# Moving the mean and variance of three layer norms from VectorE to GpSimd in a graph network kernel, with a new stage order

## The chip, the cores and the metric

The kernel runs on one core of a Trainium2 chip. The metric is the device time of one execution in microseconds (us). Five engines work side by side, each through its own instructions in order: TensorE (PE; its weight loads are PEld), VectorE (DVE), ScalarE (ACT), GpSimd (POOL) and SyncE (SP, which issues the DMAs). They wait for one another through semaphores.

## The reference

The input is x of 16 graphs x 512 nodes x 128 features and one 512 x 512 adjacency. Four layers follow one another, each with a residual and a layer norm without gain or bias:

```python
def _layernorm(x, axis=-1, eps=1e-05):
    m = jnp.mean(x, axis=axis, keepdims=True)
    v = jnp.var(x, axis=axis, keepdims=True)
    return (x - m) / jnp.sqrt(v + eps)
...
x = _layernorm(x + _L0_gnn_ref(...))   # gated recurrent unit over the graph, 5 steps
x = _layernorm(x + _L1_gnn_ref(...))   # graph attention: masked row softmax, elu
x = _layernorm(x + _L2_gnn_ref(...))   # Chebyshev convolution, powers of adj
x = _layernorm(x + _L3_gnn_ref(...))   # edge scores normalised over all pairs, column softmax
```

The change concerns the last three norms, called 1, 2 and 3 in the code (the first is norm 0), and the shift that keeps the row softmax of the second layer from overflowing.

## The kernel before

A graph's 512 nodes lie on 128 partitions in NT = 4 tiles. The first layer runs as a loop over groups of 4 graphs and takes the first 550 us or so; the change doesn't touch it apart from an access pattern. The rest of the program is a software pipeline over the 16 graphs: `ticks` writes out tick after tick, and in each tick an engine goes through a fixed list of stages, each stage on the graph `t - lag`. The lists, one for each engine, stand at the end of the engine's block and are the whole schedule: a stage further down in the list is issued later, whatever is ready.

A norm on VectorE is `row_stats` (four bn_stats, L807: six numbers for each row, which are count, mean and squared deviations of the even elements, then the same of the odd ones), then `row_moments` (four bn_aggr, L815, then one instruction that adds epsilon, L820 or L822). GpSimd's `root` raises the result to the power -1/2 (L1085), and `normalise` on VectorE applies mean and factor to the four tiles (L847). For norm 3 ScalarE applies them instead (L623), with the product `-mean * rstd` that VectorE makes in `centres` (L833). `moments_of` is `row_stats` and `row_moments` together. GpSimd also makes the low part of a split number (`x2_low`, L1095, 128x512, read by TensorE's `once`), and the factor of the pair scores (`pair_root`, L1090).

Around these, VectorE's stages in a tick are: `scores` (L944, four masked row maxima from PSUM), `shifts` (L954 to L959), `probabilities` (L965), `scaled_rows`, `elu_relu` and `elu_residual` (L977, L983, L998), `pair_terms` (L1023), `pair_spread`, `pair_variance`, `column_terms` (L1032), `edge_scores` (L1039), `leaky` (L1054), `column_inverse` (L1059) and `sigmoid_residual` (L1064). ScalarE makes the exponentials of the edges (`edge_exp`, L696), copies (L559, among them `x2_high`, the high part that `x2_low` waits for), `shares` (yN, L702) and the last norm's output. TensorE's `gather` waits for `shares`, and `once` stands behind `gather`.

Of the kernel before, what the change touches and what calls it, by code (L numbers as in the profile page):

```python
# [52 lines left out]
def build(nc, x_nat, x_tr, adj_nat, adj_tr, keep_pack, temp_pack, out):  # L53
# [7 lines left out]
    with ExitStack() as ctx:  # L61
# [3 lines left out]
        def sem(name):  # L65
            return ctx.enter_context(nc.semaphore(name))
# [74 lines left out]
        centre = {i: sb(f"centre{i}", [NT]) for i in BY_SCALAR}  # L141
        row_max, s_max, s_leak, shift = (sb(n, [NT]) for n in ("row_max", "s_max", "s_leak", "shift"))
        bias_1, bias_s, row_sum, row_inv = (sb(n, [NT]) for n in ("bias_1", "bias_s", "row_sum", "row_inv"))
# [14 lines left out]
        def sems(names):  # L158
# [22 lines left out]

        norm_done, norm_chain, var_ready, rstd_ready = (
            [sem(f"{n}{i}") for i in range(4)] for n in ("norm_done", "norm_chain", "var_ready", "rstd_ready"))
        centre_ready = {i: sem(f"centre_ready{i}") for i in BY_SCALAR}
# [133 lines left out]
        def _(pe):  # L318
# [230 lines left out]

            ticks(pe, ((twice, 4), (prob_turn_3, 2), (project, 1), (attend, 2, 0), (near_row, 1),  # L550
                   (gather, 5), (once, 3), (pair_means, 4), (x2_turn, 3), (attend, 2, 1),
                   (pair_sums, 4), (pair_row, 4), (attend, 2, 2), (attend, 2, 3),
                   (adj_square, 1), (x1_turn, 0), (weigh, 3), (prob_turns, 1), (prob_turn_2, 1)))


        @block.scalar
        def _(act):
# [147 lines left out]
            def sigmoid(b):  # L705
# [3 lines left out]

            ticks(act, ((line_exps, 1, 1), (u_cols, 3), (x2_cols, 3), (line_exps, 1, 2), (line_exps, 1, 3),  # L710
                   (normed, 4, 0), (normed, 4, 1), (elu_exp, 2), (normed, 4, 2), (x1_cols, 0),
                   (normed, 4, 3), (g_rows, 3), (prob_cols, 1, 0), (prob_cols, 1, 1),
                   (prob_cols, 1, 2), (edge_exp, 4, 0), (edge_exp, 4, 1), (edge_exp, 4, 2),
                   (edge_exp, 4, 3), (prob_cols, 1, 3), (projected, 0), (shares, 4),
                   (x2_high, 2), (normalise, 5, 3), (adj2_rows, 1), (sigmoid, 4),
                   (line_exps, 0, 0)))


        @block.vector
        def _(dve):  # L720
# [89 lines left out]
            def row_moments(b, i):  # L810
                wait(dve, norm_chain[i], 2 * b + 1)
                if not isinstance(b, int):
                    carry(0)
                for t in range(NT):
                    last = nc.vector.bn_aggr(moments[i][:, t, :], stats[i][:, t, :])  # L815
                last.then_inc(norm_chain[i], 1)
                wait(dve, norm_chain[i], 2 * b + 2)
                spread = moments[i][:, :, 1]
                if i == 2:
                    done = ts(var_eps[i][:, :], spread, LN_EPS, 0.25, ALU.add, ALU.mult)  # L820
                else:
# [13 lines left out]

            def normalise(b, i, half=None):

                src, dst = ln_source(b, i), (tile_of(one(b)), tile_of(x2N), tile_of(of_graph(x3N)))[i]
                wait(dve, rstd_ready[i], b + 1)
                if i == 1:  # L840
                    wait(dve, x2_turned, b)
                    wait(dve, x2_lo_ready, b)
                if i == 2:
                    wait(dve, x4pre_ready, b)
                    wait(dve, shares_ready, b - 1)
                for t in range(NT) if half is None else (2 * half, 2 * half + 1):
# [214 lines left out]
            def sigmoid_residual(b):  # L1061
# [3 lines left out]

            ticks(dve, ((last_group, 1, 1), (pair_terms, 4, 0), (pair_terms, 4, 1), (probabilities, 1, 0),
                   (last_group, 1, 2), (sigmoid_residual, 5), (pair_spread, 4),
                   (probabilities, 1, 1), (pair_variance, 4), (moments_of, 5, 3),
                   (column_terms, 4), (last_group, 1, 3), (probabilities, 1, 2),
                   (scaled_rows, 2), (edge_scores, 4, 0), (probabilities, 1, 3),  # L1070
                   (edge_scores, 4, 1), (last_group, 1, 4), (last_group, 2, 6), (elu_relu, 2),
                   (edge_scores, 4, 2), (last_group, 1, 5), (elu_residual, 2),
                   (edge_scores, 4, 3), (leaky, 4, 0), (column_shifts, 4), (leaky, 4, 1),
                   (leaky, 4, 2), (row_inverse, 1), (last_group, 0, 0), (leaky, 4, 3),
                   (moments_of, 2, 1), (column_inverse, 4), (centres, 5, 3), (moments_of, 3, 2),
                   (normalise, 2, 1), (scores, 0), (normalise, 3, 2), (shifts, 0)))


        @block.gpsimd
        def _(pool):  # L1080
            pool.wait_ge(x4pre_ready, 1)

            def root(b, i):
                wait(pool, var_ready[i], b + 1)
                nc.gpsimd.tensor_tensor(rstd[i][:, :], var_eps[i][:, :], minus_half[:, :],  # L1085
                    ALU.pow).then_inc(rstd_ready[i], 1)

# [61 lines left out]
```

## Time and profile before

| | |
|---|---|
| time, median of 3 runs | 976.82 us (975.95 to 977.62) |
| the profiled execution: own time | 973.92 us |
| its span in the profile | 972.1 us |
| busy share of the span | PE 94%, PEld 81%, DVE 86%, ACT 69%, POOL 10% |
| mean granted TensorE clock | 0.98 of full |
| instructions | DVE 2523, POOL 100 |

The page's shares are means over a recurrent part and a pipelined part that differ; what the change is worth has to be read in the pipelined part, which ends at 972.1 us. Times below are in us from the start of the span unless they are durations.

### The profile page before, as it was taken

How to read it: one execution, taken by the hardware profiler on the slowest of the kernel's cores; microseconds unless marked ns; L12 is line 12 of the kernel's file. 1: busy time of each engine (PE TensorE's matmuls, PEld its weight loads, DVE VectorE, ACT ScalarE, POOL GpSimd, SP SyncE). 2: the span in 40 equal slices, each digit the busy share in tenths (PEclk: the TensorE clock that was granted, in tenths of full speed). 3: DMA queues.
4: the chain of work that ended last, by engine and by line, in shares of the span. 5: the costliest groups of instructions: out<-in, count | busy, mean ns of one | idle time of the engine just before them, and what ended most of it. 6: DMA issues, size and time to landing. Idle time of an engine off the chain costs nothing.

```text
span 972.1 us, 16285 instructions
## 1 busy us (share of the span) xinstructions
PE 909.5 (94%) x5206; PEld 783.6 (81%) x5206; DVE 837.0 (86%) x2523; ACT 671.9 (69%) x1239; POOL 95.5 (10%) x100
## 2 busy tenths in 40 slices
PE   4999999999999999999999698899999999999872
PEld 3888888888888888888888458799999999999762
DVE  5788888888898888888888676999999999999873
ACT  3666666666666666666666366788888888888654
POOL 0000000000000000000000001222222222222210
PEclk9999999999999999999999799999999999999996
DMA  9000001000010000010000000000000000000000
GB/s 350 1 0 0 0 12 33 0 1 0 0 32 11 0 0 0 22 33 1 0 0 0 11 12 22 13 1 34 33 23 24 23 24 23 24 23 12 12 23 22
DMA packets 8551, 20.74 MB, mean 21 GB/s; under 512 B 944, under 2 KB 944, under 8 KB 7984
## 3 DMA queue, kind: packets, MB, share of 16 engines
q1 hardware_dynamic: 8496, 20.06, 5.6%
q8 instruction: 28, 0.46, 0.2%
q14 instruction: 27, 0.22, 0.1%
HBM read 11.67 MB, written 4.19 MB: 16 GB/s over the span
## 4 chain that ended last, share of the span: by engine, by line
PE 59%; DVE 31%; issue 5%; ACT 4%; DMA 1%; POOL 0%; POOLq 0%; SPq 0%; ACTq 0%; DVEq 0%
PE bank L330 8%; PE bank L333 8%; PE bank L331 8%; PE bank L362 6%; PE bank L364 6%; PE bank L363 6%; PE bank L338 4%; PE bank L325 4%; PE bank L323 4%; PE bank L324 4%; DVE edge L1054 3%; DVE stats L807 3%; DVE state L965 3%; DVE state L944 3%; DVE edge L1039 3%
## 5 line engine op out<-in xcount | busy, mean ns | idle before, releaser
L330 PE MATMUL bank<-adjT_hi,hN 128*128 128x512 f32 x384 | 152.0, 396 | 14.6 <-DVE adjT_lo L726 9.9
L331 PE MATMUL bank<-adjT_lo,hN 128*128 128x512 f32 x384 | 150.3, 391 | 0.0
L1085 POOL TENSOR_TENSOR rstd<-var_eps,minus_half 128x4 f32<-128x4 f32 x64 | 66.0, 1032 | 758.9 <-DVE var_eps L822 738.2
L588 ACT ACTIVATE work<-bank,bias_r 128x512 f32<-128x512 f32 x80 | 55.2, 690 | 109.3 <-PE bank L364 109.3
L333 PE MATMUL bank<-adjT_hi,hN 128*128 128x512 f32 x384 | 103.0, 390 | 0.0
L330 PEld LDWEIGHTS bank<-adjT_hi,hN 128*128 128x128 f32 x384 | 72.7, 189 | 29.6 <-issue 15.0
L559 ACT ACTIVATE mT_hi<-bank 128x512 fp32r<-128x512 f32 x80 | 47.9, 599 | 55.9 <-PE bank L333 55.9
L331 PEld LDWEIGHTS bank<-adjT_lo,hN 128*128 128x128 f32 x384 | 72.7, 189 | 14.7
L333 PEld LDWEIGHTS bank<-adjT_hi,hN 128*128 128x128 f32 x384 | 72.1, 188 | 15.2
L546 PE MATMUL bank<-yN,edge 128*128 128x128 f32 x512 | 63.2, 283 | 20.5 <-ACT yN L702 20.4
L546 PEld LDWEIGHTS bank<-yN,edge 128*128 128x128 f32 x512 | 60.2, 197 | 24.2 <-ACT yN L702 24.2
L912 DVE TENSOR_TENSOR work<-work,state 128x512 f32<-128x512 f32 x80 | 55.4, 692 | 27.8 <-ACT work L597 27.8
L362 PE MATMUL bank<-mT_hi,w_hi 128*128 128x512 f32 x160 | 69.5, 434 | 0.0
L726 DVE TENSOR_TENSOR hN<-bank,hN 128x512 fp32r<-128x512 f32 x64 | 44.3, 691 | 27.8 <-ACT hN L559 27.8
L475 PE MATMUL bank<-gatN,work 128*128 128x128 f32 x512 | 65.5, 277 | 0.8 <-ACT work L559 0.8
L559 ACT ACTIVATE parts<-work 128x512 fp32r<-128x512 f32 x80 | 50.6, 633 | 20.2 <-DVE work L903 20.2
L364 PE MATMUL bank<-mT_lo,w_hi 128*128 128x512 f32 x160 | 63.1, 394 | 0.0
L363 PE MATMUL bank<-mT_hi,w_lo 128*128 128x512 f32 x160 | 62.9, 393 | 0.0
L726 DVE TENSOR_TENSOR parts<-work,parts 128x512 fp32r<-128x512 f32 x80 | 55.4, 692 | 8.4 <-ACT parts L559 0.7
L515 PE MATMUL bank<-gN,adj2T 128*128 128x128 f32 x512 | 60.0, 275 | 2.5 <-ACT gN L559 2.5
L475 PEld LDWEIGHTS bank<-gatN,work 128*128 128x128 f32 x512 | 60.7, 192 | 1.1 <-ACT work L559 1.1
L515 PEld LDWEIGHTS bank<-gN,adj2T 128*128 128x128 f32 x512 | 58.4, 192 | 3.3 <-ACT gN L559 3.3
(163 smaller groups left out, 2311.3 us busy)
## 6 DMA issues: line engine op xcount, KB each, us to landing
state<-x_tr SPq DMA_DIRECT2D x16, 256.0 KB, 2.8
x1N<-x_all SPq DMA_DIRECT2D x16, 256.0 KB, 2.3
out<-x_all SPq DMA_DIRECT2D x16, 256.0 KB, 2.0
x_all<-x_nat SPq DMA_DIRECT2D x3, 1024.0 KB, 14.6
adjT<-adj_tr SPq DMA_DIRECT2D x2, 512.0 KB, 5.1
edge<-adj_nat SPq DMA_DIRECT2D x1, 1024.0 KB, 10.6
x_all<-x_nat SPq DMA_DIRECT2D x1, 768.0 KB, 8.2
work<-temp_pack SPq DMA_DIRECT2D x1, 512.0 KB, 8.5
```

The lines of the kernel that those rows point to most:

```text
L330: mm(psum, xN_hi[:, j, :], aT_hi[:, j, :], start=(j == 0), stop=False)
L331: mm(psum, xN_hi[:, j, :], aT_lo[:, j, :], start=False, stop=False)
L333: last = mm(psum, xN_lo[:, j, :], aT_hi[:, j, :], start=False, stop=(j == NT - 1))
L362: mm(psum, wt_hi, mv_hi, start=start, stop=False, skip_group_check=True)
L363: mm(psum, wt_lo, mv_hi, start=False, stop=False, skip_group_check=True)
L364: return mm(psum, wt_hi, mv_lo, start=False, stop=stop, skip_group_check=True)
L475: last = mm(A0[:, i * D:(i + 1) * D], probT[:, j, i * P:(i + 1) * P], of_graph(gatN)[:, j, 0:D], start=(j == 0), stop=(j == NT - 1))
L515: last = mm(psum, adj2T[:, j, t * P:(t + 1) * P], gN[:, j, :], start=False, stop=(j == NT - 1), skip_group_check=True)
L546: last = mm(C0[:, i * D:(i + 1) * D], edge[:, j, i * P:(i + 1) * P], yN[:, j, :], start=(j == 0), stop=(j == NT - 1))
L559: return nc.scalar.activation(dst, src, ACT.Copy)
L726: return tt(dst, whole, hi.bitcast(F32), ALU.subtract)
L1085: nc.gpsimd.tensor_tensor(rstd[i][:, :], var_eps[i][:, :], minus_half[:, :], ALU.pow).then_inc(rstd_ready[i], 1)
```

## The change

For norms 1, 2 and 3 VectorE keeps `row_stats` only. `spread_root` on GpSimd takes the halves of bn_stats' output: it adds even and odd means and squared deviations, squares the difference of the means, scales the three results by constants (set by nine memsets at the program's start), adds two of them and epsilon, and takes the power. Every step but the first two waits for the one ahead. For norm 3 it also makes `centre`. `centres` and `row_moments` of these norms are gone from VectorE. In `shifts` the leaky maximum is one instruction in place of two. All four stage lists are new.

```diff
+            def spread_root(b, i):
+                c = Chain(pool, spread_step[i], 5, b)
+                wait(pool, norm_chain[i], b + 1)
+                wait(pool, norm_done[i], b)
+                even, odd = stats[i][:, :, 1:3], stats[i][:, :, 4:6]
+                ptt(sums[i][:, :, 0:2], even, odd, ALU.add)
+                c.link(ptt(apart[i][:, :], even[:, :, 0], odd[:, :, 0], ALU.subtract))
+                c.link(ptt(sums[i][:, :, 2], apart[i][:, :], apart[i][:, :], ALU.mult))
+                c.link(ptt(shares_of[i][:, :, :], sums[i][:, :, :], factors[i][:, :, :], ALU.mult))
+                c.link(ptt(var_eps[i][:, :], shares_of[i][:, :, 1], shares_of[i][:, :, 2], ALU.add))
+                c.link(nc.gpsimd.tensor_scalar(var_eps[i][:, :], var_eps[i][:, :],
+                                               (LN_EPS, LN_EPS / 4, 4 * LN_EPS)[i - 1], None, ALU.add))
+                c.close()
+                last = ptt(rstd[i][:, :], var_eps[i][:, :], minus_half[:, :], ALU.pow)
+                last.then_inc(rstd_ready[i], 1)
+                if i in BY_SCALAR:
+                    wait(pool, rstd_ready[i], b + 1)
+                    ptt(centre[i][:, :], mean[i], rstd[i][:, :], ALU.mult).then_inc(centre_ready[i], 1)
...
-                c.link(ts(s_leak[:, :], s_max[:, :], SLOPE, None, ALU.mult))
-                c.link(tt(shift[:, :], s_max[:, :], s_leak[:, :], ALU.max))
+                c.link(stt(shift[:, :], s_max[:, :], SLOPE, s_max[:, :], ALU.mult, ALU.max))
...
-            ticks(pool, ((root, 4, 2), (x2_low, 3), (pair_root, 4), (root, 5, 3), (root, 2, 1)))
+            ticks(pool, ((spread_root, 3, 1), (spread_root, 4, 2), (x2_low, 3), (pair_root, 4),
+                   (spread_root, 5, 3)))
```

First place: VectorE, in the middle of the pipeline, from the end of the leaky maxima (`edge<-edge`) to the first normalised tile of norm 1 (`x2N`). `stats1` and `stats2` are the outputs of bn_stats for norms 1 and 2. Before:

```order
L1054 SCALAR_TENSOR_TENSOR edge<-edge 128x512
L807 BN_STATS stats1<-x2pre 128x6 x4
L815 BN_AGGR moments1<-stats1 128x2 x4
L822 TENSOR_SCALAR var_eps1<-moments1 128x4
L1059 RECIPROCAL col_inv<-col_sum 128x4
L833 SCALAR_TENSOR_TENSOR centre3<-moments3,rstd3 128x4
L807 BN_STATS stats2<-bank5 128x6 x2
L807 BN_STATS stats2<-bank3 128x6 x2
L815 BN_AGGR moments2<-stats2 128x2 x4
L820 TENSOR_SCALAR var_eps2<-moments2 128x4
L847 TENSOR_SCALAR x2N<-x2pre,moments1,rstd1 128x128 x4
```

and with the change:

```order
L1052 SCALAR_TENSOR_TENSOR edge<-edge 128x512
L817 BN_STATS stats1<-x2pre 128x6 x4
L1052 SCALAR_TENSOR_TENSOR edge<-edge 128x512 x2
L817 BN_STATS stats2<-bank5 128x6 x2
L817 BN_STATS stats2<-bank3 128x6 x2
L1057 RECIPROCAL col_inv<-col_sum 128x4
L968 RECIPROCAL row_inv<-row_sum 128x4
L846 TENSOR_SCALAR x2N<-x2pre,shares_of1,rstd1 128x128 x4
```

The statistics of norm 1 have moved ahead of the last two leaky maxima, so that these two, the statistics of norm 2 and two reciprocals now stand between `stats1` and the instruction that needs its result. Behind `x2N` the four `scores` follow in both, but `shifts` now comes ahead of norm 2's `normalise`.

Second place: GpSimd, the work of norms 1 and 2 in one tick. Before:

```order
L1085 TENSOR_TENSOR rstd1<-var_eps1,minus_half 128x4
L1085 TENSOR_TENSOR rstd2<-var_eps2,minus_half 128x4
L1095 TENSOR_TENSOR hN<-x2N,hN 128x512
L1090 TENSOR_TENSOR e_rstd<-e_var,minus_half 128x1
L1085 TENSOR_TENSOR rstd3<-var_eps3,minus_half 128x4
```

and norm 2 with the change, up to `x2_low` (norms 1 and 3 have the same seven, norm 3 an eighth for `centre3`):

```order
L1093 TENSOR_TENSOR sums2<-stats2 128x4x2
L1094 TENSOR_TENSOR apart2<-stats2 128x4
L1095 TENSOR_TENSOR sums2<-apart2 128x4
L1096 TENSOR_TENSOR shares_of2<-sums2,factors2 128x12
L1097 TENSOR_TENSOR var_eps2<-shares_of2 128x4
L1098 TENSOR_SCALAR var_eps2<-var_eps2 128x4
L1101 TENSOR_TENSOR rstd2<-var_eps2,minus_half 128x4
L1114 TENSOR_TENSOR hN<-x2N,hN 128x512
```

Each norm's one instruction has become seven, and `x2_low` (`hN<-x2N,hN`) stands behind the whole of norm 2.

Third place: ScalarE, from the shares of the edges to the first exponentials of the next graph. Before:

```order
L702 ACTIVATE yN<-work,col_inv 128x128 x4
L559 ACTIVATE hN<-x2N 128x512
L623 ACTIVATE x_all<-x4pre,centre3,rstd3 128x128 x4
L708 ACTIVATE sgN<-bank6 128x512
L645 ACTIVATE work<-state,bias_1 128x512
```

and with the change:

```order
L709 ACTIVATE yN<-work,col_inv 128x128 x4
L630 ACTIVATE x_all<-x4pre,centre3,rstd3 128x128 x4
L566 ACTIVATE hN<-x2N 128x512
L652 ACTIVATE work<-state,bias_1 128x512
L653 ACTIVATE work<-state,bias_s 128x512
L715 ACTIVATE sgN<-bank6 128x512
```

`x2_high` (`hN<-x2N`) has moved behind the four instructions of the last norm, and with it `x2_low` on GpSimd.

## Rows read from the trace of the kernel before

**Rows 1.** Windows of the first and last of twelve equal ticks, all engines.

```profile
core 0: us, PE busy (x) PEld busy (x) DVE busy (x) ACT busy (x) POOL busy (x), PEclk, DMA share, GB/s
634.86:657.53 22.67, 22.17 (x173) 20.98 (x171) 22.16 (x102) 19.89 (x42) 4.93 (x5) 1.00 0.02 7
883.32:905.90 22.58, 21.68 (x160) 20.10 (x159) 21.97 (x110) 19.37 (x40) 4.92 (x5) 1.00 0.04 14
```

**Rows 2.** Timeline of TensorE in one tick, the wait ahead of `gather`.

```profile
766.80 3.84 PE L546 MATMUL bank<-yN,edge 128*128 128x128 f32 x32 [0.50 <-ACT yN L702]
```

**Rows 3.** Timeline of VectorE in the same tick: start, us, engine, line, operation, tiles.

```profile
760.82 1.29 DVE L1054 SCALAR_TENSOR_TENSOR edge<-edge 128x512 f32<-128x512 f32 x2
...
764.22 0.88 DVE L807 BATCH_NORM_STATS2 stats<-bank 128x6 f32<-128x128 f32 x4
...
765.66 1.11 DVE L847 TENSOR_SCALAR x2N<-x2pre,moments,rstd 128x128 f32<-128x128 f32 x4
766.69 0.68 DVE L944 CUSTOM_DVE_ANT_0 state<-bank,mask 128x512 f32<-128x512 f32 x1
...
769.14 1.36 DVE L847 TENSOR_SCALAR work<-bank,moments,rstd 128x128 f32<-128x128 f32 x4
...
770.60 0.17 DVE L955 TENSOR_SCALAR s_leak<-s_max 128x4 f32<-128x4 f32 x1
770.81 0.16 DVE L956 TENSOR_TENSOR shift<-s_max,s_leak 128x4 f32<-128x4 f32 x1
```

**Rows 4.** Timeline of ScalarE in the same tick.

```profile
763.07 0.71 ACT L696 ACTIVATE edge<-edge,col_shift 128x512 f32<-128x512 f32 x1
...
764.93 0.67 ACT L559 ACTIVATE gatN<-bank 128x390 f32<-128x390 f32 x2 [0.30 <-PE bank L446]
765.48 1.27 ACT L702 ACTIVATE yN<-work,col_inv 128x128 f32<-128x128 f32 x4
766.81 0.63 ACT L559 ACTIVATE hN<-x2N 128x512 fp32r<-128x512 f32 x1
767.35 1.63 ACT L623 ACTIVATE x_all<-x4pre,centre,rstd 128x128 f32<-128x128 f32 x4
```

**Rows 5.** Groups of GpSimd instructions by line: busy us, mean ns, idle before.

```profile
L1085 POOL TENSOR_TENSOR rstd<-var_eps,minus_half 128x4 f32<-128x4 f32 x64 | 66.0, 1032 | 758.9 <-DVE var_eps L822 738.2 <-DVE var_eps L820 20.7
L1095 POOL TENSOR_TENSOR hN<-x2N,hN 128x512 fp32r<-128x512 f32 x16 | 20.4, 1276 | 11.6 <-ACT hN L559 11.6
L1090 POOL TENSOR_TENSOR e_rstd<-e_var,minus_half 128x1 f32<-128x1 f32 x16 | 8.8, 551 | 101.4 <-DVE e_var L1015 101.4
L1143 POOL MEMSET const-bfloat16-1.0<- 128x1 bf16 x1 | 0.1, 101 | 0.0
```

**Rows 6.** Timeline, VectorE and GpSimd: a power that starts within a two-input instruction.

```profile
566.83 0.68 DVE L965 SCALAR_TENSOR_TENSOR state<-work 128x512 f32<-128x512 f32 x1
567.00 1.39 POOL L1085 TENSOR_TENSOR rstd<-var_eps,minus_half 128x4 f32<-128x4 f32 x1 [9.80 <-DVE var_eps L822]
```

**Rows 7.** Timeline, GpSimd and VectorE: a two-input product that starts within `x2_low`.

```profile
903.02 1.27 POOL L1095 TENSOR_TENSOR hN<-x2N,hN 128x512 fp32r<-128x512 f32 x1 [0.65 <-ACT hN L559]
...
903.81 0.63 DVE L1023 CUSTOM_DVE_ANT_0 product<-work,a_i_row 128x128 f32<-128x128 f32 x1
...
904.37 0.28 DVE L1023 CUSTOM_DVE_ANT_0 product<-work,a_i_row 128x128 f32<-128x128 f32 x1
```

**Rows 8.** Timeline, GpSimd and VectorE: a two-input instruction that starts within a power.

```profile
776.55 0.17 DVE L822 TENSOR_SCALAR var_eps<-moments 128x4 f32<-128x4 f32 x1
...
776.80 1.02 POOL L1085 TENSOR_TENSOR rstd<-var_eps,minus_half 128x4 f32<-128x4 f32 x1 [0.84 <-DVE var_eps L822]
...
777.04 0.69 DVE L965 SCALAR_TENSOR_TENSOR state<-work 128x512 f32<-128x512 f32 x1
```

**Rows 9.** Timeline of VectorE, the last norm of the last graph.

```profile
965.12 0.87 DVE L807 BATCH_NORM_STATS2 stats<-x4pre 128x6 f32<-128x128 f32 x4
...
967.73 0.16 DVE L833 SCALAR_TENSOR_TENSOR centre<-moments,rstd 128x4 f32<-128x4 f32 x1 [1.12 <-POOL rstd L1085]
```

More of the change, by code:

```diff
@@ L141, in build @@
         centre = {i: sb(f"centre{i}", [NT]) for i in BY_SCALAR}
-        row_max, s_max, s_leak, shift = (sb(n, [NT]) for n in ("row_max", "s_max", "s_leak", "shift"))
+        sums = {i: sb(f"sums{i}", [NT, 3]) for i in (1, 2, 3)}
+        shares_of = {i: sb(f"shares_of{i}", [NT, 3]) for i in (1, 2, 3)}
+        apart = {i: sb(f"apart{i}", [NT]) for i in (1, 2, 3)}
+        mean = {i: shares_of[i][:, :, 0] for i in (1, 2, 3)}
+        mean[0] = moments[0][:, :, 0]
+        factors = {i: sb(f"factors{i}", [NT, 3]) for i in (1, 2, 3)}
+        row_max, s_max, shift = (sb(n, [NT]) for n in ("row_max", "s_max", "shift"))
         bias_1, bias_s, row_sum, row_inv = (sb(n, [NT]) for n in ("bias_1", "bias_s", "row_sum", "row_inv"))
@@ L179, in build @@
             "h_turned hN_hi_ready hN_lo_ready")
-        norm_done, norm_chain, var_ready, rstd_ready = (
-            [sem(f"{n}{i}") for i in range(4)] for n in ("norm_done", "norm_chain", "var_ready", "rstd_ready"))
+        norm_done, norm_chain, var_ready, rstd_ready, spread_step = (
+            [sem(f"{n}{i}") for i in range(4)] for n in ("norm_done", "norm_chain", "var_ready", "rstd_ready",
+                                                  "spread_step"))
         centre_ready = {i: sem(f"centre_ready{i}") for i in BY_SCALAR}
@@ L548, in gather @@
                 last.then_inc(gathered_ready, 1)
[L550 to L553, printed above, removed]
+            ticks(pe, ((prob_turns, 2), (prob_turn_2, 2), (twice, 4), (prob_turn_3, 2), (project, 1),
+                   (attend, 2, 0), (near_row, 1), (attend, 2, 1), (gather, 5), (once, 3),
+                   (x2_turn, 3), (pair_means, 4), (attend, 2, 2), (pair_sums, 4), (attend, 2, 3),
+                   (pair_row, 4), (adj_square, 1), (x1_turn, 0), (weigh, 3)))
         @block.scalar
@@ L730, in carry @@
                 nc.vector.memset(carrier[:, site:site + 1], 0.0)
+            for i, half, size in ((1, 0.5, 1.0), (2, 0.5, 0.25), (3, -0.5, 1.0)):
+                for c, share in enumerate((half, size / D, size / 4)):
+                    nc.vector.memset(factors[i][:, :, c], share)
             nc.vector.memset(minus_half[:, :], -0.5).then_inc(x4pre_ready, 1)
@@ L1064, in sigmoid_residual @@
                 tt(x4pre[:, :, :], sgN[:, :, :], of_graph(x3N)[:, :, :], ALU.add).then_inc(x4pre_ready, 1)
[L1066 to L1076, printed above, removed]
+            ticks(dve, ((row_inverse, 2), (normalise, 3, 1), (scores, 1), (shifts, 1), (last_group, 1, 1),
+                   (normalise, 4, 2), (pair_terms, 4, 0), (probabilities, 1, 0),
+                   (pair_terms, 4, 1), (last_group, 1, 2), (sigmoid_residual, 5),
+                   (probabilities, 1, 1), (pair_spread, 4), (probabilities, 1, 2),
+                   (pair_variance, 4), (row_stats, 5, 3), (column_terms, 4), (last_group, 1, 3),
+                   (scaled_rows, 2), (probabilities, 1, 3), (last_group, 1, 4),
+                   (last_group, 2, 6), (elu_relu, 2), (edge_scores, 4, 0), (edge_scores, 4, 1),
+                   (elu_residual, 2), (edge_scores, 4, 2), (edge_scores, 4, 3),
+                   (last_group, 1, 5), (leaky, 4, 0), (column_shifts, 4), (leaky, 4, 1),
+                   (row_stats, 2, 1), (last_group, 0, 0), (leaky, 4, 2), (leaky, 4, 3),
+                   (row_stats, 3, 2), (column_inverse, 4)))
         @block.gpsimd
```

33 lines of the change are left out of this document (12 added, 21 removed).

## The prediction, made before the changed kernel ran

> **What bounds the kernel now.** The page's shares of busy time mix two parts, so I read the windows of the pipelined part first. Twelve ticks from 634.86 to 905.90 take 22.59 us each, and in them VectorE and TensorE are both busy for about 22.1 us [rows 1]: either could be the bound. The waits tell which. TensorE's idle half microsecond a tick is a wait for yN [rows 2], which ScalarE makes from VectorE's results; VectorE, in its timeline, goes from one instruction into the next with none. So VectorE's own work sets the tick, and TensorE is close behind: 22.1 us is the most it needs, its weight loads alone need 20.9 [rows 1]. Since ends of matmuls overlap in the busy time, I take 21.8 as its floor, nearer to the upper row. GpSimd is busy for 4.9 us a tick, and little waits for it.
>
> **What leaves VectorE.** In norm 2, 1.44 us pass from the first bn_stats to the normalised tile behind the aggregation [rows 3]. The four bn_stats take 0.88 with an overlap of 0.06, so 0.62 us were aggregation, epsilon and the gaps of their chain. Three norms: 1.86 us. The step that goes from `shifts` is 0.21 us from its start to the next start [rows 3]. The product for `centre` and the constants at the program's start, which lie beside the first loads, I count as nothing; both are small next to the bounds below. VectorE's work falls from 22.58 to **20.5 us** a tick, below TensorE's floor.
>
> **What GpSimd gets.** Seven instructions for each norm in place of one, and an eighth in norm 3. The power costs 1.03 us on 4 elements and 0.55 on one [rows 5], which leaves 0.40 for none: that is my upper bound for a small GpSimd instruction, since a power has more to set up than an addition. The lower bound is the memset with 0.10 [rows 5]. I take 0.25, in the middle, because neither row is the same operation; the 512-element subtraction, at 1.28 us, can't decide it. Between a result and the GpSimd instruction that waits for it pass 0.08 us [rows 8]. Undisturbed, a norm's chain then lasts 0.08 + two free steps of 0.25 + four linked steps of 0.33 + 0.08 + 1.02 = 3.0 us.
>
> **Norm 1 is the step that I think fails.** In the new list only two leaky maxima (0.61 us apart [rows 3]), the statistics of norm 2 (0.8) and two reciprocals (0.1) stand between norm 1's statistics and its `normalise`: 2.1 us of cover for a chain of 3.0. And the chain doesn't run undisturbed. A power that started 0.17 us into a VectorE instruction with two SBUF inputs lasted 1.39 us in place of its usual 1.02, that is, until that instruction had read its operands [rows 6]. The leaky maximum is such an instruction, and two of them follow the statistics directly. So `sums1` gets in after the first at best, `apart1` after the second, 1.15 us behind the statistics. From there: five steps of 0.33 (`apart1` to the epsilon) and the power, 1.02: the factor of norm 1 is there after **3.8 us**, and VectorE stands still for 3.8 - 2.1 = 1.7 us in every tick. Everything behind `x2N` on VectorE moves by that. Bounds: with steps of 0.10 + 0.08 the wait is 1.0, with 0.40 + 0.08 it is 2.5.
>
> **Then `x2_low` meets `shifts`.** A product with two SBUF inputs that came up while `x2_low` was running took 0.63 us in place of 0.28 and ended 0.15 us after `x2_low` did [rows 7]: VectorE is held too, and for as long as the 512 elements are read. Before, `x2_low` fell into `scores`, which read one operand from PSUM, and nothing was held. Where does it fall now? Counted from the end of norm 1's statistics, ScalarE does the last exponential after the second leaky maximum (1.3 to 2.1), a copy for TensorE and the pair of gatN, 0.55 each (the pair's start to the next start), yN in 1.3, the last norm in 1.6, `x2_high` in 0.6 [rows 4]: 6.7. GpSimd, in its order, is through with norm 2's chain at 3.8 + 3.0 = 6.8. So `x2_low` reads from 6.8 to 8.1. On VectorE `x2N` starts at 3.85, takes 1.03, `scores` take 2.45 [rows 3], and `shifts`, whose first instruction has two SBUF inputs, comes at 7.3: held for 0.75 us. Bounds: nothing, if `x2_low` misses it, and 1.3, its whole length.
>
> Norm 3's steps run beside a probability, a residual and two edge scores, all with two SBUF inputs; four of them can make one of these wait for a short read. Bounds are nothing and a whole step of 0.25 each; I take 0.05, 0.2 us a tick, since a power in flight didn't lengthen the two-input instruction that began 0.24 us into it (0.69, as usual [rows 8]).
>
> The Trainium skill, page "SBUF — State Buffer", section "Who interferes with whom", states that VectorE instructions with two SBUF inputs and GpSimd instructions that read SBUF exclude each other, the one that issues first for its whole length. The rows agree for `x2_low` and for the held power; the power in flight speaks against the whole length.
>
> **Sum.** Tick: 20.5 + 1.7 + 0.75 + 0.2 = 23.15 us against 22.59, +0.56; times 12: +6.7 us. TensorE's floor doesn't bind: `gather` can start when yN is there, at 4.5, and takes 3.8 [rows 2], so `x2_low`, done at 8.1, is just in time for `once` behind it.
>
> Beside the equal ticks: the last norm of the last graph now needs 0.82 + 3.0 + 0.33 (for `centre` on GpSimd) after 965.12, where `centre` was done 2.77 us after it [rows 9]: +1.4. The first graph's norm 1 and the last graph's norm 2 stand alone on the way likewise, some +1.2 each; the norm 3 statistics ahead of `column_terms` are shorter by 0.6 in the last tick. Together +3.2, bounds +1 and +7 by the steps' bounds. The moved stages issue no DMA themselves: SP's store of a graph waits for ScalarE's last norm, which stays within its tick, and nothing but the program's end waits for a store.
>
> So +9.9, say +10: 973.9 becomes 984 in the profiled execution's terms. The median of the runs, 976.82, lies 2.9 above that execution, and I forecast the median: **986.8 us**, slower by 1.0%. A measurement of this kernel tells about 0.2% (2 us) from no change.
>
> **Rivals.**
> - *Held, but `x2_low` misses `shifts`.* It needs `x2_low` to be 0.5 us later or earlier relative to VectorE, by TensorE's copies or GpSimd's steps. Tick 22.4: 12 x -0.19 + 3.2 = +0.9, **977.7**, with TensorE's own waits from 975 to 980. For it: both times are sums of six rows. Against: the window is as wide as `x2_low`, 1.3 us.
> - *The engines share their reads, and TensorE becomes the bound* (the other sign). If small GpSimd reads slip in between VectorE's, norm 1 takes 3.0 us or less, VectorE needs 20.5 + 0.9 + 0.2 = 21.6, and TensorE's 21.8 sets the tick: 12 x -0.79 + 3.2 = -6.3, **970.5**; with shorter steps and 21.6 for TensorE 967. For it: the row of the power in flight [rows 8]. Against: [rows 6, 7]. The point from which it decides: VectorE's new waits in a tick must stay below 2.1 us, so without a hit on `shifts` norm 1's chain below 4.0, with one of 0.75 below 3.2.
> - *Small GpSimd steps cost 0.40.* Norm 1 after 4.6, wait 2.5, a hold likely elsewhere: tick 23.2 to 24, edges +6: **990 to 999**. For it: the power's row. Against: a subtraction of 512 elements in 1.28.
> - *The rule for the whole length.* A power in flight would hold VectorE's next two-input instruction too; norm 3's would cost up to 0.9 a tick, tick 24.0: **997**. That is the rule of "SBUF — State Buffer" above, taken as it stands. Against: [rows 8].
>
> **Chances.** Forecast 0.41 (its own range 980 to 992, by 0.25 to 1.3 of hold and the wait's bounds), the miss 0.20, the shared reads 0.33, costly steps 0.04, whole length 0.02. The two holds [rows 6, 7] bear the forecast, but each is one event, and none shows who wins between back-to-back VectorE instructions. Faster by over 0.2%: 0.33 + 0.05 of the miss = 0.38. Slower: 0.39 of the forecast, 0.05 of the miss and the 0.06 = 0.50. Within: 0.10 of the miss and 0.02 of the forecast, by a small hold = 0.12. The range must take in most of the shared reads and of the forecast: 967 to 993.
>
> **What would show it.** Right: in each tick VectorE waits for the factor of norm 1 at its `normalise` for 1 us or more; GpSimd's `sums1` or `apart1` last longer than `sums2`; `s_max` or a neighbour lasts up to 1 us; ticks above 22.6 with TensorE idle for over 1 us. Wrong: no wait at `x2N`, small steps all alike at 0.2 us, ticks at 21.8 and TensorE without idle time.

## The result, and the profile after the change

| | before | changed |
|---|---|---|
| median of the runs beside each other | 977.04 us (4 runs, 975.95 to 977.62) | 989.45 us (4 runs, 986.66 to 990.48) |
| profiled execution: own time, span | 973.92, 972.1 us | 986.66, 984.6 us |
| VectorE, GpSimd busy over the span | 837.0, 95.5 us | 820.1, 187.1 us |

The changed kernel is slower: ratio 1.0119, interval 1.0095 to 1.0143. The forecast was 986.8 us. Both profiled executions lie some 3 us below their kernel's median, so spans can be compared with spans.

One tick in the middle of the pipelined part, as a window with the busy time of each engine:

```profile
core 0: us, PE busy (x) PEld busy (x) DVE busy (x) ACT busy (x) POOL busy (x), PEclk, DMA share, GB/s
753.84:777.01 23.17, 22.40 (x170) 20.94 (x170) 21.38 (x83) 19.90 (x42) 10.81 (x25) 1.00 0.06 24
```

The tick is 23.17 us long where it was 22.6 [rows 1]. VectorE is busy for 21.4 of it, where it was 22.0 to 22.2: it has less work and now stands still for 1.8 us a tick, where it was 0.5 to 0.6. The waits from 620 to 900 us name what the engines wait for (total, times, longest):

```profile
ACT work L652 <- DVE bias_s L957: 23.0, 12, 2.5
DVE x2N L846 <- POOL rstd L1101: 11.5, 12, 1.0
...
DVE stats L817 <- PE bank L522: 6.6, 12, 0.6
```

Once a tick VectorE waits 1.0 us for the factor of norm 1 (rstd, from GpSimd) and 0.6 for TensorE. ScalarE waits nearly 2 us for the shifts (bias_s), which come late. VectorE's timeline of the tick shows where (the idle time ahead of an instruction and its releaser stand in brackets):

```profile
768.73 0.86 DVE L817 BATCH_NORM_STATS2 stats<-x2pre 128x6 f32<-128x128 f32 x4
769.51 1.28 DVE L1052 SCALAR_TENSOR_TENSOR edge<-edge 128x512 f32<-128x512 f32 x2
771.34 0.89 DVE L817 BATCH_NORM_STATS2 stats<-bank 128x6 f32<-128x128 f32 x4 [0.54 <-PE bank L522]
772.14 0.16 DVE L1057 RECIPROCAL col_inv<-col_sum 128x4 f32<-128x4 f32 x1
...
773.33 1.22 DVE L846 TENSOR_SCALAR x2N<-x2pre,shares_of,rstd 128x128 f32<-128x128 f32 x4 [0.96 <-POOL rstd L1101]
774.47 0.68 DVE L943 CUSTOM_DVE_ANT_0 state<-bank,mask 128x512 f32<-128x512 f32 x1
...
777.02 0.84 DVE L953 TENSOR_TENSOR s_max<-gatN,row_max 128x4 f32<-128x4 f32 x1
777.90 0.16 DVE L954 SCALAR_TENSOR_TENSOR shift<-s_max 128x4 f32<-128x4 f32 x1
```

And GpSimd's timeline of the same tick:

```profile
769.68 1.18 POOL L1093 TENSOR_TENSOR sums<-stats 128x8 f32<-128x8 f32 x1 [3.51 <-DVE stats L817]
770.81 0.20 POOL L1094 TENSOR_TENSOR apart<-stats 128x4 f32<-128x4 f32 x1
...
772.26 1.03 POOL L1101 TENSOR_TENSOR rstd<-var_eps,minus_half 128x4 f32<-128x4 f32 x1
773.26 0.20 POOL L1093 TENSOR_TENSOR sums<-stats 128x8 f32<-128x8 f32 x1
...
776.57 1.28 POOL L1114 TENSOR_TENSOR hN<-x2N,hN 128x512 fp32r<-128x512 f32 x1 [0.67 <-ACT hN L566]
```

The first sum of norm 1 takes 1.18 us and that of norm 2, the same instruction, 0.20. The long one lies beside the two leaky maxima (edge, L1052) and ends within 0.1 us of their end. `x2_low` (hN, L1114) starts at 776.57, and `s_max`, 128x4 elements, starts within it and takes 0.84 us. It ends at 777.86, when `x2_low` does.

**The account of the span, +12.5 us.** The first matmul, which waits for the loads, comes 1.8 us later. From there to the first `s_max` it is 0.3 more, from the first `s_max` to the fifth 1.7 more, the eleven distances of `s_max` from the fifth to the last are 5.7 longer (254.1 for 248.5), and from the last `s_max` to the end it takes 3.0 longer. The loads' part can't be put down to the change: in the runs below the first matmul came 0.4 to 1.8 us later than in the profile of before, by 1.3 even where the norms and all lists are those of before (e8).

### The profile page after: what moved, and what is told of

It reads as the page before. It is cut to its first block, busy times and chain, and to the rows that moved or that the text cites. A ratio compares the mean times of both kernels' runs of the same rounds, so it can differ in the third digit from the quotient of the medians.

```text
span 984.6 us, 16373 instructions
## 1 busy us (share of the span) xinstructions
PE 918.2 (93%) x5206; PEld 788.6 (80%) x5206; DVE 820.1 (83%) x2260; ACT 672.3 (68%) x1239; POOL 187.1 (19%) x404
## 4 chain that ended last, share of the span: by engine, by line
PE 61%; DVE 25%; POOL 5%; issue 5%; ACT 3%; DMA 1%; SPq 0%; POOLq 0%; ACTq 0%; DVEq 0%
PE bank L337 8%; PE bank L340 8%; PE bank L338 8%; PE bank L369 6%; PE bank L371 6%; PE bank L370 6%; PE bank L345 4%; PE bank L330 4%; PE bank L332 4%; PE bank L331 4%; DVE state L963 3%; DVE state L943 3%; DVE edge L1037 3%; DVE stats L817 2%; DVE product L1021 2%
## 5 line engine op out<-in xcount | busy, mean ns | idle before, releaser
L337 PE MATMUL bank<-adjT_hi,hN 128*128 128x512 f32 x384 | 153.1, 399 | 15.9 <-DVE adjT_lo L733 11.7
L1085 POOL TENSOR_TENSOR rstd<-var_eps,minus_half 128x4 f32<-128x4 f32 x16 | 16.7, 1043 | 558.2 <-DVE var_eps L828 558.2
L340 PE MATMUL bank<-adjT_hi,hN 128*128 128x512 f32 x384 | 104.7, 395 | 0.0
L482 PE MATMUL bank<-gatN,work 128*128 128x128 f32 x512 | 70.1, 281 | 1.0 <-ACT work L566 1.0
L652 ACT ACTIVATE work<-state,bias 128x512 f32<-128x512 f32 x64 | 45.9, 717 | 36.6 <-DVE bias_s L957 36.3
```

What stands on the lines that cost most here:

```text
L337: mm(psum, xN_hi[:, j, :], aT_hi[:, j, :], start=(j == 0), stop=False)
L340: last = mm(psum, xN_lo[:, j, :], aT_hi[:, j, :], start=False, stop=(j == NT - 1))
L482: last = mm(A0[:, i * D:(i + 1) * D], probT[:, j, i * P:(i + 1) * P], of_graph(gatN)[:, j, 0:D], start=(j == 0), stop=(j == NT - 1))
```

## The experiments

The tick below is the mean distance of the eleven starts of `s_max` from the fifth graph to the last, read from VectorE's timeline. Of these eleven the first is 0.7 us shorter than the others in the changed kernel, in e2 and in e3 (22.48 for 23.17 in the changed kernel), since the hold of `s_max` begins with the sixth graph. `s_max` undisturbed takes 0.15 to 0.16 us. Each ratio is to the kernel before, run on the same chip beside it.

| run | median us | ratio, interval | tick us | wait at x2N | s_max takes |
|---|---|---|---|---|---|
| before | 977.0 | | 22.59 | none | 0.15 |
| changed | 989.45 | 1.0119, 1.0095 to 1.0143 | 23.10 | 1.0 | 0.84 |
| e1 shifts late | 984.41 | 1.0066, 1.0041 to 1.0092 | 22.87 | 1.0 | 0.15 |
| e2 norm 1 back | 988.30 | 1.0111, 1.0088 to 1.0134 | 23.20 | none | 0.88 |
| e3 all moments back | 1000.23 | 1.0226, 1.0198 to 1.0254 | 23.85 | none | 0.88 |
| e4 old lists | 985.43 | 1.0085, 1.0062 to 1.0107 | 22.87 | 1.4 | 0.15 |
| e5 old lists, norm 1 back | 976.35 | 0.9999, 0.9983 to 1.0015 | 22.51 | 0.3 | 0.15 |
| e6 a quarter of x2_low | 978.01 | 1.0004, 0.9983 to 1.0025 | 22.47 | 1.0 | 0.16 |
| e7 x2_high first | 977.92 | 1.0009, 0.9992 to 1.0026 | 22.47 | 1.0 | 0.16 |
| e8 short shifts alone | 975.48 | 0.9991, 0.9976 to 1.0006 | 22.53 | none | 0.15 |
| e9 norm 1 behind leaky | **969.84** | **0.9923, 0.9904 to 0.9943** | 22.04 | none | 0.16 |
| e10 leaky ahead | 981.34 | 1.0041, 1.0024 to 1.0058 | 22.70 | 1.2 | 0.16 |

**e1, the shifts later.** In VectorE's list the shifts go behind norm 2's normalise, away from `x2_low`:

```diff
-(scores, 1), (shifts, 1), (last_group, 1, 1), (normalise, 4, 2), (pair_terms, 4, 0)
+(scores, 1), (last_group, 1, 1), (normalise, 4, 2), (shifts, 1), (pair_terms, 4, 0)
```

> The changed kernel with one swap in VectorE's list: shifts behind norm 2's normalise instead of ahead of it. Theory (two new waits on VectorE set the tick of 23.17 us, one of them s_max held by x2_low for 0.69 us): x2_low now falls beside norm 2's normalise, which reads PSUM; s_max lasts 0.2 us, the tick falls to 22.5 and the time to 980 to 983. Rival A (TensorE's chain through the pair sums sets the tick, and VectorE's waits only fill what is left): s_max is short but the tick stays at 23.2 and the time at 987 to 991.

Measured 984.41 us, between the theory and the rival. `s_max` isn't held, and 0.23 us of the tick went. The rest came back as a new wait of VectorE, for the row exponentials that start from the shifts (L653, from 620 to 880 us):

```profile
DVE x2N L846 <- POOL rstd L1101: 9.8, 11, 1.0
...
DVE state L963 <- ACT work L653: 6.1, 11, 0.6
```

The hold costs something, but moving the held instruction is no measure of it, since ScalarE waits for that instruction.

**e2, norm 1 aggregated on VectorE again,** right behind its statistics, with GpSimd doing its power alone:

```diff
+        mean[1] = moments[1][:, :, 0]
-                   (row_stats, 2, 1), (last_group, 0, 0), (leaky, 4, 2), (leaky, 4, 3),
+                   (moments_of, 2, 1), (last_group, 0, 0), (leaky, 4, 2), (leaky, 4, 3),
-            ticks(pool, ((spread_root, 3, 1), (spread_root, 4, 2),
+            ticks(pool, ((root, 3, 1), (spread_root, 4, 2),
```

> The changed kernel with norm 1's aggregation back on VectorE (four bn_aggr and epsilon there, one power on GpSimd); norms 2 and 3 and all lists stay. Theory: VectorE has 0.6 us more work a tick, but the power is there after about 2.2 us, so the wait at x2N falls from 0.96 to under 0.3, x2N and shifts come 1 us earlier and x2_low misses shifts; tick 21.8 to 22.1, set by TensorE, time 971 to 976, faster than the kernel before too. Rival B (the new stage lists cost the time, whoever does the moments): 985 or more. Rival C (GpSimd's many small reads slow VectorE throughout): 980 to 985.

Measured 988.30 us: the theory missed by far, and the time is rival B's. The wait at `x2N` is gone, but the tick is no shorter. VectorE's timeline:

```profile
768.60 1.09 DVE L847 TENSOR_SCALAR x2N<-x2pre,moments,rstd 128x128 f32<-128x128 f32 x4
770.57 0.69 DVE L944 CUSTOM_DVE_ANT_0 state<-bank,mask 128x512 f32<-128x512 f32 x1 [0.88 <-PE bank L445]
...
773.14 0.88 DVE L954 TENSOR_TENSOR s_max<-gatN,row_max 128x4 f32<-128x4 f32 x1
```

The scores now wait 0.88 us for TensorE (`near_row`), and `s_max` is held by `x2_low` as before. The aggregation stands ahead of the two leaky maxima and delays them by 0.6 us. Behind them come, by the timelines, the last edge exponentials, the copy of the probabilities, `attend`, `near_row` and the scores. That this loop set the tick was read, not shown by this run. e9 puts the aggregation elsewhere, but with the exchange of e7 besides, so that the place alone was not tried.

**e3, all moments on VectorE as before, in the new lists** (the centres for ScalarE are formed there too, behind `column_inverse`):

```diff
-(row_stats, 5, 3) ... (row_stats, 2, 1) ... (row_stats, 3, 2), (column_inverse, 4)
+(moments_of, 5, 3) ... (moments_of, 2, 1) ... (moments_of, 3, 2), (column_inverse, 4), (centres, 5, 3)
-            ticks(pool, ((spread_root, 3, 1), (spread_root, 4, 2), (x2_low, 3), (pair_root, 4), (spread_root, 5, 3)))
+            ticks(pool, ((root, 3, 1), (root, 4, 2), (x2_low, 3), (pair_root, 4), (root, 5, 3)))
```

> The changed kernel with the moments of all three norms back on VectorE, as in the kernel before, but with the new lists and the shorter shifts. Theory: VectorE needs 22.4 us a tick again and waits little at x2N (the power is covered); shifts and x2_low come close to each other, so a hold of up to 0.5 us may stay; tick 22.4 to 22.9, time 976 to 983. Rival B (the new lists cost the time): 986 or more, near the changed kernel.

Measured 1000.23 us, the slowest of all, on rival B's side and far beyond the changed kernel: within the new lists the work on GpSimd saves 11 us (12 for norms 2 and 3 alone, e2 against e3), and the new lists with the old work cost 23, the hold of `s_max` included. Whether the offload gains or loses hangs on the lists: in the old ones it loses 8 us (e4). `s_max` over the 16 graphs (minimum, median and longest in ns, first and last start) is held here by `x2_low` too, though GpSimd does nothing but powers beside it:

```profile
L964 DVE TENSOR_TENSOR s_max<-gatN,row_max x16: 161/879/882, 565.0 to 897.8; 128x4 f32<-128x4 f32 x16
```

**e4, the changed work in the four old lists** (`row_stats` where `moments_of` stood, `spread_root` where `root` stood, no centres on VectorE; of the diff GpSimd's list is shown):

```diff
-            ticks(pool, ((spread_root, 3, 1), (spread_root, 4, 2), (x2_low, 3), (pair_root, 4), (spread_root, 5, 3)))
+            ticks(pool, ((spread_root, 4, 2), (x2_low, 3), (pair_root, 4), (spread_root, 5, 3), (spread_root, 2, 1)))
```

> The changed kernel's GpSimd moments and shorter shifts with the four stage lists of the kernel before. Theory: norm 1's chain follows statistics without two-input instructions behind it, so its first step lasts 0.2 us and the chain 2.7, with only 1.0 us of cover: VectorE waits 1.7 us at x2N; x2_low falls into scores again and holds nothing; tick 22.2 to 22.4, time 975 to 981, faster than the changed kernel by about 10 us. Rival D (the new lists are what makes the GpSimd moments bearable): 992 or more.

Measured 985.43 us, only 4 us better than the changed kernel: between the two expectations. No hold, but a longer wait for norm 1's factor (VectorE's waits from 620 to 880 us):

```profile
DVE x2N L846 <- POOL rstd L1101: 15.7, 11, 1.4
```

**e5, e4 with norm 1 aggregated on VectorE.** Norms 2 and 3 stay on GpSimd:

```diff
+        mean[1] = moments[1][:, :, 0]
-(row_stats, 2, 1)
+(moments_of, 2, 1)
-(spread_root, 2, 1)
+(root, 2, 1)
```

> Norm 1 is aggregated on VectorE again, norms 2 and 3 stay on GpSimd, all four lists are those of the kernel before. With everything on GpSimd and the old lists the tick was 22.87 us, of which 1.4 us was the normalise of norm 1 waiting for its factor. Theory (the chain of norm 1 is the only one without cover): the wait goes, four bn_aggr and one more instruction come back (0.6 us), norm 2's chain lies beside the normalise of norm 1 and the scores (3.5 us), x2_low does not meet s_max. Tick 21.9 to 22.3, time 967 to 974 us: faster than the kernel before. Rival A (the order of the old lists has TensorE or ScalarE as the next bound): tick 22.5, 975 to 979. Rival B (GpSimd's power meets a run of two-input VectorE work and is held): norm 2's normalise waits for its factor 0.5 us or more, tick 22.7 or more, 979 to 985.

Measured 976.35 us: rival A. The wait of norm 1 was worth 8 to 9 us. But in the old lists nothing is left of the saved VectorE work: some 1.4 us a tick by the prediction's count is gone from VectorE, the tick is 22.51 where it was 22.59, VectorE waits 0.3 us for norm 1 and 0.3 for TensorE, and TensorE waits for yN, as before [rows 2].

**e6, only a quarter of x2_low.** The lists stay. The low part of x2 is left out for three of four tiles:

```diff
-                nc.gpsimd.tensor_tensor(x2N_lo, x2N[:, :, :], x2N_hi.bitcast(F32),
+                nc.gpsimd.tensor_tensor(x2N_lo[:, 0:1], x2N[:, 0:1, :], x2N_hi[:, 0:1].bitcast(F32),
```

> The changed kernel with the low part of x2 formed for the first of its four tiles alone (the other three are left out, the second product reads what lay there). x2_low should take 0.3 to 0.4 us in place of 1.28 and s_max should be held by 0.1 us at most in place of 0.69; nothing else changes, the lists least. Theory (the hold of s_max lies wholly on the loop that sets the tick): tick 22.5 us, time 980 to 983. Rival (the hold was hidden half, since without it another wait ends there, as it was when the shifts were moved late): tick 22.8 to 22.9, 984 to 987. If the time stays at 988 to 990, the hold costs nothing and the tick is set by something else.

Measured 978.01 us, better than the theory's 980 to 983. `x2_low` takes 0.46 us, and `s_max` isn't held:

```profile
L1114 POOL TENSOR_TENSOR hN<-x2N,hN x10: 456/457/460, 657.8 to 860.1; 128x128 fp32r<-128x128 f32 x10
```

```profile
L953 DVE TENSOR_TENSOR s_max<-gatN,row_max x16: 161/161/164, 563.1 to 883.0; 128x4 f32<-128x4 f32 x16
```

The tick falls by 0.63 us in the mean and from 23.17 to 22.47 in its even part, the whole hold of 0.69, with GpSimd's moments and both waits untouched. So the hold lies wholly on the loop that sets the tick. The median fell by 11.4 us, more than the 7 of eleven ticks. Some 2 more went in the ramp (72.7 us from the first `s_max` to the fifth, for 74.5); the rest I leave to the scatter of single executions, which reaches from 973 to 982 us for this kernel.

**e7, ScalarE's x2_high first.** One pair of entries in ScalarE's list is exchanged, so that `x2_low` comes earlier:

```diff
-                   (normalise, 5, 3), (x2_high, 2), (line_exps, 0, 0), (sigmoid, 4),
+                   (x2_high, 2), (normalise, 5, 3), (line_exps, 0, 0), (sigmoid, 4),
```

> The changed kernel with ScalarE's x2_high ahead of its normalise of norm 3, so that x2_low begins earlier against s_max. Theory: x2_low begins 0.6 us earlier than now (it can't begin before norm 2's chain on GpSimd ends), s_max is held 0.1 to 0.2 us in place of 0.69, tick 22.7, time 982 to 985. Rival: the chain of norm 2 on GpSimd is what x2_low waits for, and the hold moves by under 0.2 us: 987 to 990. A third way: ScalarE's normalise of norm 3, now 0.6 us later, delays the tanh and the residual behind it: 989 or more.

Measured 977.92 us: better than expected. Norm 2's power lets `x2_low` go at 771.12, and it ends at 772.39 with `s_max` starting at 772.26. The first row is GpSimd's, the others are VectorE's:

```profile
771.12 1.27 POOL L1114 TENSOR_TENSOR hN<-x2N,hN 128x512 fp32r<-128x512 f32 x1
```

```profile
768.57 1.22 DVE L846 TENSOR_SCALAR x2N<-x2pre,shares_of,rstd 128x128 f32<-128x128 f32 x4 [0.95 <-POOL rstd L1101]
...
772.26 0.16 DVE L953 TENSOR_TENSOR s_max<-gatN,row_max 128x4 f32<-128x4 f32 x1
```

An overlap of 0.13 us with the end of `x2_low` holds nothing. The whole loss of the changed kernel against the kernel before is undone by the place of one copy on ScalarE. What keeps it from a gain is the wait for norm 1, unchanged.

**e8, the short shifts alone,** in the kernel before:

```diff
-                c.link(ts(s_leak[:, :], s_max[:, :], SLOPE, None, ALU.mult))
-                c.link(tt(shift[:, :], s_max[:, :], s_leak[:, :], ALU.max))
+                c.link(stt(shift[:, :], s_max[:, :], SLOPE, s_max[:, :], ALU.mult, ALU.max))
```

> The kernel before with only the row shifts in one operation less (scalar_tensor_tensor max in place of a product and a maximum), lists and norms as before. Theory (the shifts lie on the loop that sets the tick): 0.17 to 0.2 us less in each of 12 ticks, 974 to 976. Rival (TensorE or the later waits take it up): 976.5 to 978.

Measured 975.48 us, within the theory's range, but the ratio's interval holds 1, and the tick is 0.05 us shorter in place of 0.2. TensorE's wait for yN stays at 0.5 us a tick (640 to 880 us):

```profile
PE bank L546 <- ACT yN L702: 5.0, 10, 0.5
```

So 0.2 us less VectorE work in this part of the tick gave about a quarter of itself.

**e9, e7 with norm 1 aggregated on VectorE, behind the leaky maxima,** so that the leaky maxima aren't delayed and norm 2's statistics cover the power:

```diff
+        mean[1] = moments[1][:, :, 0]
-(leaky, 4, 3), (row_stats, 3, 2)
+(leaky, 4, 3), (row_moments, 2, 1), (row_stats, 3, 2)
-            ticks(pool, ((spread_root, 3, 1), (spread_root, 4, 2),
+            ticks(pool, ((root, 3, 1), (spread_root, 4, 2),
```

> Run e7_high_first (x2_high ahead of ScalarE's normalise of norm 3, tick 22.47 us) with norm 1's aggregation on VectorE again, put behind the two leaky maxima and ahead of norm 2's statistics; GpSimd takes only its power, norms 2 and 3 stay there. In e7 the chain that sets the tick goes through norm 1 on GpSimd: 3.7 us from its statistics to x2N, 1.0 of it a wait of VectorE. Here: two leaky maxima 1.28, four bn_aggr and epsilon 0.65, the power 1.05 beside norm 2's statistics, about 3.0. Theory (norm 1's chain is the next bound, TensorE close behind it): tick 21.8 to 22.2 us, no wait at x2N over 0.3, time 970 to 975. Rival (VectorE's work or TensorE's gather is the bound, and what the wait gives the aggregation takes): tick 22.4 to 22.6, 976 to 979.

Measured 969.84 us: faster than the kernel before by 0.77%, and some 2% below the changed one. No run has this order with all moments on VectorE, so the gain isn't divided between the order and the offload. VectorE's timeline of a tick, then GpSimd's power of norm 1, then windows of four ticks:

```profile
758.11 0.86 DVE L818 BATCH_NORM_STATS2 stats<-x2pre 128x6 f32<-128x128 f32 x4
758.89 1.28 DVE L1053 SCALAR_TENSOR_TENSOR edge<-edge 128x512 f32<-128x512 f32 x2
760.08 0.37 DVE L826 BATCH_NORM_AGGREGATE moments<-stats 128x2 f32<-128x6 f32 x4
...
761.78 1.22 DVE L847 TENSOR_SCALAR x2N<-x2pre,moments,rstd 128x128 f32<-128x128 f32 x4
763.38 0.69 DVE L944 CUSTOM_DVE_ANT_0 state<-bank,mask 128x512 f32<-128x512 f32 x1 [0.38 <-PE bank L445]
```

```profile
760.74 1.01 POOL L1086 TENSOR_TENSOR rstd<-var_eps,minus_half 128x4 f32<-128x4 f32 x1 [5.19 <-DVE var_eps L829]
```

```profile
682.00:772.00 90.00, 90.00 (x688) 85.29 (x687) 86.78 (x362) 81.37 (x173) 34.38 (x72) 1.00 0.07 25
```

From the end of norm 1's statistics to `x2N` it is 2.8 us in place of 3.7. VectorE's only wait left that the profile lists is 0.4 us a tick for TensorE, and TensorE is busy in all 90 us of the window: at 22.04 us a tick it now reads as the bound.

**e10, the leaky maxima ahead of norm 1's statistics,** otherwise e7:

```diff
-                   (row_stats, 2, 1), (last_group, 0, 0), (leaky, 4, 2), (leaky, 4, 3),
+                   (leaky, 4, 2), (leaky, 4, 3), (row_stats, 2, 1), (last_group, 0, 0),
```

> Run e7_high_first with both last leaky maxima ahead of norm 1's statistics, so that no run of two-input VectorE work stands beside GpSimd's first sum of norm 1. Theory (that sum takes 1.18 us because two back-to-back two-input instructions of VectorE keep it out): it takes 0.2 us here, the chain from the statistics to x2N 2.7 to 2.8 us in place of 3.7; but the statistics begin 1.28 us later, so x2N comes 0.3 us later and the tick is 22.6 to 22.9, 979 to 983. Rival (the first sum is long for another reason, its first word from VectorE's statistics or its three-dimensional operands): it still takes over 0.9 us, tick 23.5 or more.

Measured 981.34 us. VectorE's statistics and normalise, and GpSimd's first sum:

```profile
766.99 0.86 DVE L817 BATCH_NORM_STATS2 stats<-x2pre 128x6 f32<-128x128 f32 x4
...
770.60 1.22 DVE L846 TENSOR_SCALAR x2N<-x2pre,shares_of,rstd 128x128 f32<-128x128 f32 x4 [1.18 <-POOL rstd L1101]
```

```profile
767.93 0.20 POOL L1093 TENSOR_TENSOR sums<-stats 128x8 f32<-128x8 f32 x1 [4.71 <-DVE stats L817]
```

With no two-input VectorE instruction beside it, the first sum takes 0.20 us: the 1.18 needs the two leaky maxima. The chain, undisturbed, is 2.75 us from the end of the statistics (767.85) to `x2N`, and the tick is 0.23 longer than in e7, since the maxima no longer cover any of it.

## Why the prediction held, step by step

**VectorE's own work sets the tick of before.** If it does, it does so by little. In the old lists e8 takes 0.2 us a tick from VectorE and e5 some 1.4, and the tick falls by 0.05 and 0.08 alone. So another loop of some 22.5 us stood right behind VectorE's work, where I had TensorE's 21.8. Which one stays open; TensorE waits for yN in both.

**VectorE's work, 20.5 us a tick.** It was too small. The busy time, 21.38 less the hold of 0.69, is 20.7, but the figure stood for all of the tick that is neither wait nor hold, and that is 23.17 - 1.50 - 0.69 = 20.98 (the two waits, 1.50, are below). e6 and e7, which keep the waits and have no hold, confirm it with a tick of 22.47. The aggregation went as counted: from norm 2's statistics to the next instruction it is 0.80 us (771.34 to 772.14), for 1.44 with it. But some starts lie further apart in the new order: from `x2N` to the first score it is 1.14 us (773.33 to 774.47), for 1.03 [rows 3], and by the timelines four more places add 0.06 to 0.11 each.

**The small GpSimd step, 0.25.** It is 0.20 us in GpSimd's timeline, so the chain is 2.75 in place of 3.0 us.

**Norm 1, factor after 3.8 us, wait 1.7.** `x2N` started 3.74 us after the statistics. VectorE's waits up to there are 0.54 and 0.96, together 1.5; the first is booked to TensorE, whose bank is late. I let `sums1` get in after the first leaky maximum and `apart1` after the second, 1.15 us behind the statistics. `sums1` got in only after both, but `apart1` followed directly, at 1.22; the shorter steps behind it made up for the difference. e10 shows that the maxima hold it. e9 shows what norm 1's chain on GpSimd costs in e7 as a whole: 0.43 us of the tick (22.47 to 22.04) and 8 us of the time.

**x2_low against shifts, hold 0.75.** `x2_low` began 6.98 us after norm 1's statistics (predicted 6.8) and `s_max` 7.43 after them (7.3); the hold was 0.69. I gave both limits of `x2_low`, ScalarE's copy at 6.7 and GpSimd's chain at 6.8. The chain's steps were shorter, so that ScalarE's copy came last, and that is why the exchange on ScalarE in e7 worked. e6 and e7 take the hold away in two different ways, and in both the tick goes from 23.10 to 22.47, below the 22.59 of before: this one instruction on four elements is more than the whole loss of the tick. The Trainium skill, page "SBUF — State Buffer", section "Who interferes with whom", states that a VectorE instruction with two SBUF inputs contends with a GpSimd instruction that reads SBUF, that the shared port pair is an exclusive lock, and, where it speaks of VectorE's 2-port modes, that whoever issues first gets the pair for the whole instruction. For `x2_low` against `s_max` the trace agrees but for its last 0.13 us (e7).

**Norm 3's steps, 0.2 us on VectorE.** This term failed: VectorE lost nothing and GpSimd paid. The timeline of GpSimd in the changed kernel, and VectorE's two-input instructions beside it, of which the last two began within the power:

```profile
786.31 0.58 POOL L1097 TENSOR_TENSOR var_eps<-shares_of 128x4 f32<-128x4 f32 x1
786.98 0.55 POOL L1098 TENSOR_SCALAR var_eps<-var_eps 128x4 f32<-128x4 f32 x1
787.62 1.32 POOL L1101 TENSOR_TENSOR rstd<-var_eps,minus_half 128x4 f32<-128x4 f32 x1
```

```profile
786.75 0.69 DVE L981 SCALAR_TENSOR_TENSOR x2pre<-rl,x_all 128x512 f32<-128x512 f32 x1
787.36 0.69 DVE L1037 CUSTOM_DVE_ANT_0 edge<-scaled,adjT 128x512 f32<-128x512 f32 x1
...
787.97 0.69 DVE L1037 CUSTOM_DVE_ANT_0 edge<-scaled,adjT 128x512 f32<-128x512 f32 x1
...
788.58 0.69 DVE L996 SCALAR_TENSOR_TENSOR x2pre<-ex,x2pre 128x512 f32<-128x512 f32 x1
```

The small steps take up to 0.4 us longer beside VectorE's two-input instructions, and the power 0.3; VectorE's instructions keep their 0.69. With the rule of the whole length, two instructions that start within a power would both be longer; that rival is out.

**The tick, +0.56.** 23.17 in the even part, where the sum gave 23.15. The two waits and the hold were the right mechanism, but that the sum agrees so closely is luck: VectorE's work was 0.5 too small, and the waits (0.2), the hold (0.06) and norm 3's term (0.2) were as much too large. Two of the signs named fell short: the wait at `x2N` is 0.96 us where 1 or more was named, and TensorE idles 0.8 us a tick where over 1 was.

**The edges, +3.2.** They were larger. The end took 3.0 us longer where I had 2.0. In it the last norm alone took 3.86 us from the start of its statistics to the end of its centre, for 2.77 before [rows 9], +1.1 where I had +1.4. VectorE's statistics and GpSimd's centre:

```profile
976.48 0.87 DVE L817 BATCH_NORM_STATS2 stats<-x4pre 128x6 f32<-128x128 f32 x4
```

```profile
980.14 0.20 POOL L1105 TENSOR_TENSOR centre<-shares_of,rstd 128x4 f32<-128x4 f32 x1
```

From the first matmul to the fifth `s_max` it was 2.0 where I had 1.2. The loads' 1.8 were in no term. With 5.7 us for the ticks where I had 6.7, 5.0 for the edges where I had 3.2 and 1.8 for the loads, the time came out 2.7 above the forecast, within its range.

**The rivals.** "Held, but `x2_low` misses `shifts`" was priced at 977.7; e7, which makes it miss, measured 977.92, and e6 978.01. Its tick of 22.4 (measured 22.47) holds the same errors as the forecast's, which cancel. "TensorE becomes the bound" was priced at 970.5; e9 measured 969.84. But its condition was wrong: without a hit on `shifts` a norm 1 below 4.0 us was to be enough, and e6 and e7 have no hit and 3.7 us, with a tick of 22.47. The 0.5 us that VectorE's work lacked decides here. TensorE's tick was reached with norm 1 at 2.8 us and its aggregation off GpSimd, and it is 22.04 us, not 21.8. What the forecast did not see is that the new lists with the old work cost 23 us (e3), so that a verdict on the changed work can't be read from the changed kernel.

## What to carry to other kernels

When a chain of small GpSimd instructions replaces work of a full VectorE, ask of every link which two-input VectorE instructions run beside it, and of every long GpSimd instruction which small VectorE instruction starts within it: the loss here came from a 0.16 us instruction held for 0.69. Offload the chains that have cover and keep the one that VectorE itself waits for: in the new lists norms 2 and 3 on GpSimd were worth 12 us (e2 against e3), though in the old lists nothing (e5 against e8). Before an offload is given up, try the neighbours' order: one exchange on a third engine was worth 11 us.

## What was not expected of the hardware

**The first sum gets no gap between two leaky maxima, where a power gets one.** The sum stayed out through both (1.18 us for 0.20), where I had it slip in after the first. In e2 norm 1's power starts at the same point, 0.17 us into the same two maxima, and takes 1.39 us for 1.03, so it got in after the first; VectorE's row, then GpSimd's:

```profile
766.17 1.29 DVE L1053 SCALAR_TENSOR_TENSOR edge<-edge 128x512 f32<-128x512 f32 x2
```

```profile
766.34 1.39 POOL L1086 TENSOR_TENSOR rstd<-var_eps,minus_half 128x4 f32<-128x4 f32 x1 [4.12 <-DVE var_eps L829]
```

A small step of norm 3 also gets in between two back-to-back instructions of VectorE with two SBUF inputs: it starts at 786.98 beside the first and is done at 787.53, 0.17 us into the second. What sets the sum apart stays open.

**TensorE's clock in the ramp.** In two stretches behind the first graph the granted clock (last but two columns) was lower in the changed kernel. Before, then after:

```profile
560.00:580.00 20.00, 19.28 (x89) 12.06 (x88) 14.38 (x64) 12.23 (x22) 2.39 (x2) 0.94 0.04 14
580.00:600.00 20.00, 16.90 (x103) 13.60 (x102) 14.51 (x51) 14.86 (x27) 2.28 (x2) 1.00 0.07 27
```

```profile
560.00:580.00 20.00, 19.14 (x87) 12.53 (x88) 13.77 (x59) 10.25 (x20) 2.52 (x2) 0.83 0.04 14
580.00:600.00 20.00, 16.96 (x75) 11.87 (x74) 12.65 (x41) 13.93 (x25) 3.51 (x8) 0.85 0.04 14
```

Means of 0.83 and 0.85 are stretches partly at 1.2 GHz and partly at 2.4, after a change of stages in which TensorE had gaps: from 540 to 560 us it was busy for 12.7 of 20 us before and for 11.9 in the changed kernel. In e9 the same stretches had 0.91 and 1.00, in e7 0.87 and 0.91. How much of the ramp's 1.7 us is the clock's was not tried.
